# Attention rounds and expert steps written out with constant addresses, and two small products on column tiles

## The chip, the cores and the metric

The kernel runs on one core of one Trainium2 chip. The metric is the device time of one execution in microseconds (us). Durations and waits below come from one profiled execution on the hardware.

## The reference, cut to what matters

64 images become 144 tokens each (143 patches and a class token), D = 128. One attention block with 8 heads follows, then a mixture of 16 experts with 3 per token and a shared expert. Every head scores with all 128 channels, weighted by `mixing`, and has a bias per key.

```python
q = x @ Wq.T; k = x @ Wk.T
v = (x @ Wv.T).reshape(b, l, h, dh).transpose(0, 2, 1, 3)
scores = jnp.einsum('bld,hd,bsd->bhls', q, mixing, k)
cb = jnp.einsum('bsd,hd->bhs', x, Wb)                    # key bias
probs = jax.nn.softmax((scores + cb[:, :, None, :]) / scale, axis=-1)
ctx = jnp.einsum('bhls,bhsd->bhld', probs, v)
h = h + ctx.transpose(0, 2, 1, 3).reshape(b, l, d) @ Wd.T + bd
...
hidden = _swiglu(jnp.einsum('td,efd->tef', xf, expert_gate_up))
expert_out = jnp.einsum('tef,edf->ted', hidden, expert_down)
out = shared_out + jnp.einsum('tk,tkd->td', gating, sel_out)
```

## The kernel before, in words

Activations lie with the 128 channels on partitions and the 64 x 144 = 9216 tokens in columns (`xn` normalized, `resid` the residual). Stages follow each other with a barrier between them: embedding and first norm, attention, second norm, routing, experts.

**Attention** (the function `tower`, L441 to L911) works on 32 pairs of images in 33 rounds. `rounds` (L530) writes the first three and the last four rounds out and runs the 26 between them in a loop of two rounds a turn, whose waits and columns are worked out in registers. Each engine has its own `one_round`, in an order written out by hand; semaphores tie them together. Round j holds, on TensorE (L693): the values of pair j (`values`, L629), the output product of pair j-2 (`project`, L638), the scores of pair j in six groups of three (`scores`, L647; image m, group g), between them the key bias of pair j+2 (`key_bias`, L622, one product of 8 rows for each image), the queries and keys of pair j+1; then the transposes of the probabilities of pair j-1 (`turn`, L661) and its contexts (`context`, L679). A query block of 144 rows is 128 plus 16, and the 16 last queries of the 8 heads make a ninth score tile. In the same way the 16 last keys of all heads are gathered in `rest_t`, and their values in `v_rest`, spread block by block (L870); one product of 128 columns (L684) adds them to all heads' contexts, and eight products of 32 columns (L688), four on each of the four column tiles of the array in turn, add the first 128 keys.

VectorE adds the bias and takes the maxima (`maxima`, L852, a custom instruction behind a memset of one element, L857), scales q for three heads (`head`, L846), spreads `v_rest`, adds the output to the residual, and copies part of the transposes out of PSUM. ScalarE takes the exponentials (L757) and copies v, q, k, the bias, transposes and contexts out of PSUM. GpSimd normalizes the probabilities and scales q for the other heads. SyncE writes the key bias to memory and reads it back, broadcast to 128 partitions (`spread_bias`, L541).

**Experts** (L1147 to the end) run in 6 steps of 1536 tokens. A step is a shared unit and the routed units that some token of the step has chosen, found at run time: a register `used` holds a bit for each expert, and each engine goes through sixteen `If`s (L1204), jumping over the code of unused experts. In these inputs each step has 8 routed units, so 54 units run. `over_steps` (L1193) writes step 0 and step 5 out and runs steps 1 to 4 in a loop (L1225). A unit has four tiles of 384 tokens: gate and up products (L1305 to L1307, three each for high and low parts), SiLU (L1365), the product with the token's gate (L1437), the hidden product (L1408), its high and low parts (L1379, L1267), and the down products (L1312 to L1314). The shared unit also splits the next step's tokens (L1425 on VectorE, L1262 on GpSimd) and stores the last step's result (L1403). SyncE loads each routed unit's gates, broadcast to 128 partitions, as two transfers of half a unit (L1241), as soon as one of two buffers is free.

Of the kernel before, what the change touches and what calls it, by code (L numbers as in the profile page):

```python
# [8 lines left out]
ALU = mybir.AluOpType  # L9
# [181 lines left out]
def tower(nc, xp, w_tok, cols, pos, wq, wk, wv_t, wd_t, gate_t, ebias, egu_t, ed_t, ident, centring, powers, out):  # L191
    LC = IMG_LOAD * NP
    outer = ExitStack()
    with outer:
# [20 lines left out]
        wb4 = sb("wb4", [D, H])  # L215
# [7 lines left out]
        with ExitStack() as ctx:  # L223
# [175 lines left out]
            def _(dve):  # L399
# [35 lines left out]
                dve.tensor_scalar(wb4[:, :], col_sb[:, 3 + H:3 + 2 * H], 0.25, None, ALU.mult)  # L435
# [11 lines left out]
        with ExitStack() as ctx:  # L447
# [9 lines left out]
            cb_sb = sb3("cb_sb", [H, 2, L])  # L457
# [13 lines left out]
            max_note = sb3("max_note", [1, 6])  # L471
# [57 lines left out]
            def rounds(eng, one_round):  # L529

                for j in range(3):
                    one_round(j, j % 2)
                with eng.Fori(1, PAIRS // 2 - 2) as i:
                    one_round(i * 2 + 1, 1)
                    one_round(i * 2 + 2, 0)
                for j in range(PAIRS - 3, PAIRS + 1):
                    one_round(j, j % 2)

            def has(j, lo, hi):

                return not isinstance(j, int) or lo <= j <= hi  # L541

            @block.sync
            def _(sp):
                def spread_bias(p, par):
                    fixed = isinstance(p, int)
                    stored_, out_ = p * 2 + 2, p * 16 + 16
                    in_, read_ = p * 48, (p - 1) * 6
                    if not fixed:
                        stored_, out_, in_, read_ = sp.snap(stored_), sp.snap(out_), sp.snap(in_), sp.snap(read_)  # L550
                    after(sp, bias_in, in_)
                    sp.wait_ge(cb_stored, stored_)
                    sp.dma_start(cb_dram.rearrange("m h l -> h m l"), cb_sb[:, :, :]).then_inc(cb_out, 16)
                    after(sp, max_ready, read_)
                    sp.wait_ge(cb_out, out_)
# [11 lines left out]
                rounds(sp, one_round)  # L567

            @block.gpsimd
            def _(pool):  # L570
# [37 lines left out]
                rounds(pool, one_round)  # L608

            @block.tensor  # L610
            def _(pe):
                def queries(p):

                    pe.matmul(ps[:, 6, 0:PAIR], wq_t[:, :], xn[:, bass.ds(p * PAIR, PAIR)],
                              start=True, stop=True, skip_group_check=True).then_inc(q_ready, 1)

                def keys(p):

                    pe.matmul(ps[:, 7, 0:PAIR], wk_t[:, :], xn[:, bass.ds(p * PAIR, PAIR)],
                              start=True, stop=True, skip_group_check=True).then_inc(k_ready, 1)  # L620
# [877 lines left out]
```

## Time and profile before

| what | value |
|---|---|
| three runs | 1073.04, 1079.01, 1080.74 us; median 1079.01 |
| the profiled execution | 1076.34 us; its span, first to last instruction, 1074.6 us |
| PE busy (TensorE matmul) | 978.8 us, 91% of the span |
| DVE (VectorE), ACT (ScalarE), POOL (GpSimd) busy | 677.2, 655.7, 650.9 us |
| mean granted TensorE clock | 0.946 of full speed |

A busy share is a mean over stages that have different limits, so the reading goes stage by stage: a window of the trace gives each engine's busy time in that stretch, the timeline gives starts in order, and the idle time in brackets names what ended it. Matmuls are pipelined: a matmul's duration holds its drain, so what it costs the next one is the distance between starts. A float32 matmul of the program stands as two instructions (two passes) in the trace.

### The profile page before, as it was taken

To read this page: it belongs to the slowest core of one execution; us is meant where nothing else is said; L and a number is where in the kernel's file an instruction comes from. 1 tells how busy PE (TensorE), PEld (TensorE's weight loads), DVE (VectorE), ACT (ScalarE), POOL (GpSimd) and SP (SyncE) were. 2 spreads that over 40 slices of the span, in tenths; PEclk is the share of its full clock that TensorE was granted. 3 is DMA by queue.
4 is the path that set the end of the run, shared out by engine and by line. 5 is a ranking of instruction groups with operands and counts; after the bars stand their busy time and mean duration, and the time that the engine had idled before them with its cause. 6 is when DMAs were issued, how large, how long until landed. Compare 5 with 4: busy or idle time off the path is not lost. (4 is left out here: it accounts for less than half of the span.)

```text
span 1074.6 us, 25726 instructions
## 1 busy us (share of the span) xinstructions
PE 978.8 (91%) x6544; PEld 852.9 (79%) x6545; DVE 677.2 (63%) x2717; ACT 655.7 (61%) x2261; POOL 650.9 (61%) x662
## 2 busy tenths in 40 slices
PE   6999879999999999999978975899898998989997
PEld 4787658888888888888876951789897988978987
DVE  2555556666666666666653548667676666766766
ACT  1333458888887878888873341456564555746665
POOL 1444446666666666666664416757576665766666
PEclk9999979999999999999995875899999999999999
DMA  8776043333333333333303000233232332323332
GB/s 329 244 247 234 29 149 103 102 99 99 99 105 108 106 105 115 105 102 100 101 1 125 2 1 20 93 118 122 92 119 94 114 119 90 118 91 117 119 121 89
DMA packets 37236, 119.43 MB, mean 111 GB/s; under 512 B 4090, under 2 KB 15610, under 8 KB 32762
## 3 DMA queue, kind: packets, MB, share of 16 engines
q1 hardware_dynamic: 35096, 113.05, 31.5%
q10 hardware_dynamic: 2018, 5.13, 1.2%
q14 instruction: 91, 0.75, 0.3%
q8 instruction: 31, 0.51, 0.2%
HBM read 112.56 MB, written 5.60 MB: 110 GB/s over the span
## 5 line engine op out<-in xcount | busy, mean ns | idle before, releaser
L1267 POOL TENSOR_TENSOR hidden_lo<-hidden,hidden_hi 128x384 fp32r<-128x384 f32 x216 | 240.1, 1112 | 129.1 <-ACT hidden_hi L1379 127.2
L757 ACT ACTIVATE probs<-probs,neg_max 128x144 f32<-128x144 f32 x576 | 230.5, 402 | 16.4 <-DVE neg_max L859 14.6
L1437 DVE TENSOR_TENSOR silu<-silu,gates 128x384 f32<-128x384 f32 x192 | 122.8, 639 | 98.4 <-ACT silu L1365 43.3
L1379 ACT ACTIVATE hidden_hi<-hidden 128x384 fp32r<-128x384 f32 x216 | 113.3, 524 | 74.0 <-DVE hidden L1408 66.7
L1365 ACT ACTIVATE silu<-g_ps 128x384 f32<-128x384 f32 x216 | 105.5, 488 | 85.0 <-PE g_ps L1307 83.6
L859 DVE CUSTOM_DVE_ANT_0 probs<-attn_ps,bias 128x144 f32<-128x144 f32 x512 | 130.9, 302 | 33.5 <-issue 33.4
L657 PEld LDWEIGHTS attn_ps<-k_sb,y 128*128 128x128 f32 x1024 | 139.5, 192 | 9.7
L657 PE MATMUL attn_ps<-k_sb,y 128*128 128x144 f32 x1024 | 142.4, 288 | 0.0
L598 POOL TENSOR_TENSOR probs<-probs,inv_sum 128x1152 f32<-128x1152 f32 x64 | 135.3, 2115 | 0.0
L1408 DVE TENSOR_TENSOR hidden<-silu,u_ps 128x384 f32<-128x384 f32 x216 | 119.5, 553 | 14.5 <-PE u_ps L1307 2.8
L364 PE MATMUL emb_ps<-patches,wt_sb 128*128 128x286 f32 x384 | 100.3, 412 | 10.4 <-DMA patches<-xp 10.4
L757 ACT ACTIVATION_READ_ACCUMULATOR probs<-probs,neg_max 128x1 f32 x576 | 108.3, 188 | 0.0
L596 POOL TENSOR_TENSOR rest<-probs,inv_sum 128x144 f32<-128x144 f32 x64 | 27.7, 433 | 129.4 <-DVE inv_sum L844 129.4
L364 PEld LDWEIGHTS emb_ps<-patches,wt_sb 128*128 128x128 f32 x384 | 74.3, 194 | 30.6 <-issue 10.0
L584 POOL TENSOR_TENSOR y<-q_sb,mix 128x720 f32<-128x720 f32 x64 | 87.7, 1392 | 11.1 <-ACT q_sb L766 11.1
L1305 PE MATMUL u_ps<-f_hi,gu_hi 128*128 (+1 forms) x216 | 76.8, 355 | 18.3 <-DVE hidden L1408 17.3
L1305 PE MATMUL g_ps<-f_hi,gu_hi 128*128 (+1 forms) x216 | 76.2, 353 | 13.5 <-issue 6.8
L1307 PE MATMUL g_ps<-f_hi,gu_lo 128*128 (+1 forms) x216 | 74.3, 344 | 0.0
L1306 PE MATMUL g_ps<-f_lo,gu_hi 128*128 (+1 forms) x216 | 74.1, 343 | 0.0
L1306 PE MATMUL u_ps<-f_lo,gu_hi 128*128 (+1 forms) x216 | 74.0, 342 | 0.0
L1307 PE MATMUL u_ps<-f_hi,gu_lo 128*128 (+1 forms) x216 | 73.9, 342 | 0.0
L670 PE MATMUL attn_ps<-eye,probs 128*128 128x128 f32 x512 | 68.3, 277 | 3.5 <-POOL last_rest L601 3.5
(181 smaller groups left out, 2198.2 us busy)
## 6 DMA issues: line engine op xcount, KB each, us to landing
bias<-cb_dram SPq DMA_DIRECT2D x32, 1152.0 KB
gates<-gates_dram SPq DMA_DIRECT2D x96, 384.0 KB, 3.9
patches<-xp SPq DMA_DIRECT2D x32, 858.0 KB, 4.5
bias_rest<-cb_dram SPq DMA_DIRECT2D x64, 72.0 KB
out<-resid ACTq DMA_DIRECT2D x6, 768.0 KB, 3.8
gu_raw<-egu_t SPq DMA_DIRECT2D x1, 2176.0 KB, 8.2
down_raw<-ed_t SPq DMA_DIRECT2D x1, 1088.0 KB, 10.4
gates_dram<-gate_t_sb SPq DMA_DIRECT2D x18, 32.0 KB
```

The lines of the kernel that those rows point to most:

```text
L364: mm = pe.matmul(emb_ps[:, n % 2, 0:LC], wt_sb[:, k, :], patches[:, n % RAW, k, :], start=(k == 0), stop=(k == PK - 1))
L598: pool.tensor_tensor(probs[:, par, m, :, 0:LM], probs[:, par, m, :, 0:LM], inv.broadcast_to([128, QT, LM]), ALU.mult)
L657: mm = pe.matmul(ps[:, 3 * m + g, bass.ts(t % 3, L)], of, k_sb[:, par, m, :], start=True, stop=True, skip_group_check=True)
L757: a = act.activation(probs[:, par, m, t, :], probs[:, par, m, t, :], ACT.Exp, bias=neg_max[:, par, m, t:t + 1], scale=-1.0, accum_out=row_ ...
L859: a = dve.tensor_tensor_reduce(probs[:, par, m, t, :], ps[:, 3 * m + g, bass.ts(t % 3, L)], bias[:, par, m, t, :] if t < H else bias_rest[ ...
L1267: pool.tensor_tensor(hidden_lo[:, s, :], hidden[:, s % 2, :], hidden_hi[:, s, :].bitcast(F32), ALU.subtract).then_inc(hidden_split, 1)
L1305: pe.matmul(out_, gu_hi[:, e, w:w + D], hi, start=True, stop=False)
L1306: pe.matmul(out_, gu_hi[:, e, w:w + D], lo, start=False, stop=False)
L1307: pe.matmul(out_, gu_lo[:, e, w:w + D], hi, start=False, stop=True).then_inc(ready, 1)
L1379: act.activation(hidden_hi[:, s, :], hidden[:, s % 2, :], ACT.Identity).then_inc(hidden_high, 1)
L1408: dve.tensor_tensor(hidden[:, s % 2, :], silu[:, s % 2, :], u_ps[:, s % 2, 0:XC], ALU.mult).then_inc(hidden_ready, 1)
L1437: dve.tensor_tensor(silu[:, s % 2, :], silu[:, s % 2, :], gates[:, bass.ds(b + s * XC, XC)], ALU.mult).then_inc(gates_free if last else ga ...
```

## The change

Every attention round and every expert step is written out, with constant columns and waits. On TensorE the last keys' product and the key bias take 32 columns of the array each; the key bias of both images is one pair on two column tiles, stored by one copy, and its second place ahead of the keys is gone. The output product stands behind the first two score groups. The first 128 tokens of the values are read from `xn` itself, so one of two copies on VectorE is gone; VectorE spreads `v_rest` behind the first maxima and adds the output behind the second; the memsets of one element are gone. A routed unit's gates come in one transfer.

```diff
-            def rounds(eng, one_round):
-                for j in range(3):
+            def rounds(one_round):
+                for j in range(PAIRS + 1):
                     one_round(j, j % 2)
-                with eng.Fori(1, PAIRS // 2 - 2) as i:
-                    one_round(i * 2 + 1, 1)
-                    one_round(i * 2 + 2, 0)
-                for j in range(PAIRS - 3, PAIRS + 1):
-                    one_round(j, j % 2)
...
-                def key_bias(p, m):
-                    pe.matmul(ps[0:H, 6 + m, PAIR:PAIR + L], wb4[:, :], xn[:, bass.ds(p * PAIR + m * L, L)],
-                              start=True, stop=True, skip_group_check=True).then_inc(cb_ready, 1)
+                def key_bias(p):
+                    for m in range(2):
+                        mm = pe.matmul(ps[32 * m:32 * m + 32, 6, PAIR:PAIR + L], wb4[:, :],
+                                       xn[:, p * PAIR + m * L:p * PAIR + (m + 1) * L],
+                                       start=True, stop=True, skip_group_check=True)
+                    mm.then_inc(cb_ready, 1)
...
-                    out_ = ps[:, 3 * m + 2, CTX_AT:CTX_AT + L]
-                    pe.matmul(out_, v_rest[:, par, m, :, :].rearrange("p h c -> p (h c)"), rest_t[:, m, :],
-                              start=True, stop=False, skip_group_check=True)
+                    for q in range(4):
+                        pe.matmul(ps[32 * q:32 * q + 32, 3 * m + 2, CTX_AT:CTX_AT + L],
+                                  v_rest[:, par, m, 2 * q:2 * q + 2, :].rearrange("p h c -> p (h c)"), rest_t[:, m, :],
+                                  start=True, stop=False, skip_group_check=True)
...
                 def one_round(j, par):
                     if has(j, 0, PAIRS - 1):
                         values(j)
+                        scores(j, par, 0, 0)
+                        scores(j, par, 0, 1)
                     if has(j, 2, PAIRS):
                         project(j - 2)
-                    if has(j, 0, PAIRS - 1):
-                        scores(j, par, 0, 0)
-                        scores(j, par, 0, 1)
...
-                    dve.tensor_scalar(x_st[:, 0, :, :], by_image[:, :, 0:LM], 1.0, None, ALU.mult)
...
-                    dve.memset(max_note[:, 3 * m + g:3 * m + g + 1], 0.0)
...
-                    for half in range(2):
-                        part = bass.ts(half, XT // 2)
-                        sp.wait_ge(gates_in[half], r * 16 + 16)
-                        sp.dma_start(gates[:, bass.ds(b + half * (XT // 2), XT // 2)],
-                                     gates_dram[bass.ds(i, 1), e - 1, part].partition_broadcast(D)
-                                     ).then_inc(gates_in[half], 16)
+                    sp.wait_ge(gates_in, r * 16 + 16)
+                    sp.dma_start(gates[:, bass.ds(b, XT)], gates_dram[i:i + 1, e - 1, :].partition_broadcast(D)
+                                 ).then_inc(gates_in, 16)
...
-                load_used(0)
-                shared_unit(0)
-                routed_units(0)
-                with eng.Fori(1, XSTEPS - 1) as i:
-                    later_step(i)
-                later_step(XSTEPS - 1)
+                for i in range(XSTEPS):
+                    load_used(i)
+                    shared_unit(i)
+                    routed_units(i)
```

On TensorE, at the end of a round and the start of the next (`rest_t` and `v_rest` are the last keys and their values, `probs_t` and `v` the first 128, in brackets the semaphores waited for), a looped round of before reads:

```order
L527 REGISTER_ALU [waits t_stored_s,t_stored_v]
L684 MATMUL attn_ps<-rest_t,v_rest 128x144 [waits t_stored_v]
L688 MATMUL attn_ps<-probs_t,v 32x144 x8
L527 REGISTER_ALU [waits t_stored_s]
L684 MATMUL attn_ps<-rest_t,v_rest 128x144 [waits t_stored_s,t_stored_v]
L688 MATMUL attn_ps<-probs_t,v 32x144 x8
L631 REGISTER_ALU [waits q_copied,x_copied]
L634 MATMUL attn_ps<-wv_sb,x_st 128x128 [waits y_by_v]
L634 MATMUL attn_ps<-wv_sb,x_st 128x128 x3
L640 REGISTER_ALU
L645 MATMUL attn_ps<-ctx_sb,wd_sb 128x288 [waits ctx_stored,cb_stored]
```

And the changed kernel there:

```order
L681 MATMUL attn_ps<-rest_t,v_rest 32x144 [waits t_stored_v,t_stored_s]
L681 MATMUL attn_ps<-rest_t,v_rest 32x144 x3
L686 MATMUL attn_ps<-probs_t,v 32x144 x8
L681 MATMUL attn_ps<-rest_t,v_rest 32x144 [waits t_stored_s,t_stored_v]
L681 MATMUL attn_ps<-rest_t,v_rest 32x144 x3
L686 MATMUL attn_ps<-probs_t,v 32x144 x8
L627 MATMUL attn_ps<-wv_sb,xn 128x128 [waits y_by_v,q_copied,x_copied]
L627 MATMUL attn_ps<-wv_sb,xn 128x128
L630 MATMUL attn_ps<-wv_sb,x_st 128x128 x2
```

The product of 128 columns became four of 32, so that from the first `rest_t` product to the values every product has 32 columns, and the register work between them is gone.

Later in the same round on TensorE, around the key bias (`wb`), the queries (`wq_t`) and the keys (`wk_t`), before:

```order
L624 ISA [waits v_rest_stored,v_stored]
L624 MATMUL attn_ps<-xn,wb 8x144
L614 MATMUL attn_ps<-xn,wq_t 128x288
L653 REGISTER_ALU
L657 MATMUL attn_ps<-k_sb,y 128x144 [waits y_by_p]
L657 MATMUL attn_ps<-k_sb,y 128x144
L657 MATMUL attn_ps<-k_sb,y_rest 128x144
L624 ISA [waits added]
L624 MATMUL attn_ps<-xn,wb 8x144
L619 MATMUL attn_ps<-xn,wk_t 128x288
```

And now, with the output product ahead of it:

```order
L637 MATMUL attn_ps<-ctx_sb,wd_sb 128x288 [waits ctx_stored,k_stored]
L616 MATMUL attn_ps<-xn,wb 32x144 [waits v_rest_stored,v_stored]
L616 MATMUL attn_ps<-xn,wb 32x144
L605 MATMUL attn_ps<-xn,wq_t 128x288
L654 MATMUL attn_ps<-k_sb,y 128x144 [waits ctx_stored,y_by_p]
L654 MATMUL attn_ps<-k_sb,y 128x144
L654 MATMUL attn_ps<-k_sb,y_rest 128x144
L610 MATMUL attn_ps<-xn,wk_t 128x288 [waits added]
```

Two places of narrow products in a round became one; it still waits for the spread of `v_rest`.

That spread stands on VectorE, at the start of a round, before in this order (L831 and L832 copy tokens, L870 spreads, L839 adds the output, L859 is the first of the maxima):

```order
L831 ISA [waits v_ready]
L831 TENSOR_SCALAR x_st<-xn 128x256
L832 ISA
L832 TENSOR_SCALAR x_st<-xn 128x256
L870 TENSOR_TENSOR v_rest<-attn_ps,head_of 128x256 [waits v_stored]
L839 ISA [waits o_ready]
L839 SCALAR_TENSOR_TENSOR resid<-attn_ps,col_sb,resid 128x288
L855 ISA
L856 ISA [waits bias_in]
L857 MEMSET max_note 1x1 [waits scores_ready]
L859 ISA probs,neg_max<-attn_ps,bias 128x144
```

And now:

```order
L822 TENSOR_SCALAR x_st<-xn 128x256 [waits v_ready]
L848 ISA probs,neg_max<-attn_ps,bias 128x144 [waits scores_ready,bias_in]
L848 ISA neg_max 128x1
L848 ISA probs,neg_max<-attn_ps,bias 128x144
L848 ISA neg_max 128x1
L848 ISA probs,neg_max<-attn_ps,bias 128x144
L848 ISA neg_max 128x1
L855 TENSOR_TENSOR v_rest<-attn_ps,head_of 128x256 [waits v_stored]
```

The first maxima moved ahead of the spread, and with them the wait for the first scores.

## Rows read from the trace of the kernel before

**Rows 1.** Windows: length, busy us (instructions) by engine, clock, DMA share, GB/s
```profile
300.00:400.00 100.00, 98.00 (x865) 83.24 (x863) 68.84 (x437) 82.36 (x373) 69.26 (x71) 1.00 0.29 94
...
779.33:804.53 25.20, 25.12 (x145) 24.80 (x145) 17.95 (x33) 18.35 (x41) 18.84 (x17) 1.00 0.39 127
```

**Rows 2.** Timeline of PE in one looped round: start, us, instruction, count, idle before
```profile
311.29 1.15 PE L634 MATMUL attn_ps<-wv_sb,x_st 128*128 128x128 f32 x8
312.28 0.65 PE L645 MATMUL attn_ps<-ctx_sb,wd_sb 128*128 128x288 f32 x2
312.76 1.63 PE L657 MATMUL attn_ps<-k_sb,y 128*128 128x144 f32 x12
314.33 0.41 PE L624 MATMUL attn_ps<-xn,wb 128*8 x2
314.67 0.75 PE L614 MATMUL attn_ps<-xn,wq_t 128*128 x2
315.26 0.65 PE L657 MATMUL attn_ps<-k_sb,y 128*128 128x144 f32 x4
...
316.09 0.41 PE L624 MATMUL attn_ps<-xn,wb 128*8 x2
...
322.16 0.51 PE L684 MATMUL attn_ps<-rest_t,v_rest 128*128 128x144 f32 x2 [0.29 <-DVE rest_t L744]
322.61 0.70 PE L688 MATMUL attn_ps<-probs_t,v 128*32 128x144 f32 x16
323.23 0.51 PE L684 MATMUL attn_ps<-rest_t,v_rest 128*128 128x144 f32 x2
...
324.30 1.16 PE L634 MATMUL attn_ps<-wv_sb,x_st 128*128 128x128 f32 x8
```

**Rows 3.** Timeline of DVE in the same round
```profile
312.59 0.29 DVE L831 TENSOR_SCALAR x_st<-xn 128x256 f32 x1 [2.97 <-PE attn_ps L634]
...
317.96 0.30 DVE L859 CUSTOM_DVE_ANT_0 probs<-attn_ps,bias 128x144 f32<-128x144 f32 x1 [0.56 <-issue]
...
321.81 0.30 DVE L744 COPY rest_t<-attn_ps 128x144 f32<-128x144 f32 x1
```

**Rows 4.** Timeline of PE: the first values product of two rounds that are written out
```profile
520.03 0.38 PE L634 MATMUL attn_ps<-wv_sb,x_st 128*128 128x128 f32 x1
...
533.11 0.38 PE L634 MATMUL attn_ps<-wv_sb,x_st 128*128 128x128 f32 x1
```

**Rows 5.** Windows of the shared units of steps 1 to 4
```profile
739.03:747.36 8.33, 7.31 (x41) 6.74 (x40) 7.46 (x14) 4.62 (x11) 6.80 (x7) 1.00 0.27 96
804.53:816.37 11.84, 9.06 (x40) 8.03 (x40) 7.26 (x14) 4.18 (x11) 6.74 (x7) 0.86 0.20 69
872.83:884.03 11.20, 9.16 (x39) 8.21 (x40) 7.30 (x14) 4.18 (x11) 6.77 (x7) 0.85 0.24 73
939.44:950.32 10.88, 7.86 (x40) 6.66 (x40) 7.33 (x14) 4.08 (x11) 6.80 (x7) 1.00 0.25 75
```

**Rows 6.** Waits of the experts' stage: waiting line, releaser, us in total, times, longest
```profile
DVE resid L1403 <- issue: 11.9, 3, 4.5
```

**Rows 7.** Windows of the first four routed units of steps 0 to 5
```profile
683.18:714.07 30.89, 26.93 (x145) 24.67 (x145) 19.94 (x32) 16.09 (x39) 19.78 (x19) 1.00 0.26 86
747.36:779.33 31.97, 28.15 (x145) 26.49 (x146) 20.21 (x31) 16.23 (x39) 18.71 (x18) 0.95 0.29 102
816.37:847.64 31.27, 28.14 (x145) 26.54 (x145) 20.22 (x31) 16.23 (x39) 18.75 (x18) 0.95 0.30 102
884.03:914.25 30.22, 26.80 (x145) 24.91 (x146) 19.69 (x31) 16.12 (x39) 18.61 (x18) 1.00 0.30 106
950.32:981.20 30.88, 28.03 (x145) 26.45 (x145) 19.41 (x31) 16.21 (x39) 19.01 (x18) 0.94 0.29 104
1012.92:1041.57 28.65, 26.68 (x145) 24.78 (x145) 18.98 (x30) 16.13 (x39) 16.70 (x16) 1.00 0.33 110
```

**Rows 8.** The transfers of half a unit's gates, from issue to landing
```profile
DMA to landing us min/median/max: 3.3/3.9/5.2
```

More of the change, by code:

```diff
@@ L566, in _ @@
                 spread_bias(1, 1)
-                rounds(sp, one_round)
+                rounds(one_round)
             @block.gpsimd
@@ L607, in _ @@
                 pool.wait_ge(masks_ready, 2)
-                rounds(pool, one_round)
+                rounds(one_round)
             @block.tensor
@@ L653, in scores @@
                         pe.wait_ge(y_by_p, j * 2 + 2)
+                    if g == 2:
+                        after(pe, ctx_stored, (j - 2) * 2 + m + 1)
+                    else:
+                        if j >= 2:
+                            t_stored_after(pe, j - 2, m, g)
                     for t in range(3 * g, 3 * g + 3):
@@ L722, in one_round @@
                             context(j - 1, 1 - par, m)
-                for p in range(2):
-                    for m in range(2):
-                        after(pe, cb_stored, p * 2)
-                        key_bias(p, m)
-                pe.wait_ge(cb_stored, 4)
+                key_bias(0)
+                pe.wait_ge(cb_stored, 1)
+                key_bias(1)
                 queries(0)
@@ L731, in _ @@
                 pe.wait_ge(masks_ready, 2)
-                rounds(pe, one_round)
+                rounds(one_round)
                 project(PAIRS - 1)
@@ L785, in one_round @@
                 def one_round(j, par):
+                    if has(j, 2, PAIRS):
+                        store_context(j - 2, 1)
                     if has(j, 1, PAIRS):
@@ L815, in one_round @@
                         store_context(j - 1, 0)
-                        store_context(j - 1, 1)
-                for p in range(2):
-                    for m in range(2):
-                        store_cb(p, m)
+                store_cb(0)
+                act.wait_ge(q_ready, 1)
+                store_cb(1)
                 copy_q(0)
@@ L823, in _ @@
                 act.wait_ge(v_zero, 1)
-                rounds(act, one_round)
+                rounds(one_round)
+                store_context(PAIRS - 1, 1)
             @block.vector
@@ L880, in one_round @@
                     if has(j, 0, PAIRS - 1):
-                        maxima(j, par, 0, 1)
                         maxima(j, par, 0, 2)
@@ L910, in _ @@
                     head(0, 0, h)
-                rounds(dve, one_round)
+                rounds(one_round)
                 add_output(PAIRS - 1)
@@ L1270, in shared_unit @@
                 def shared_unit(i):
-                    base = 0 if isinstance(i, int) and i == 0 else pool.snap(tiles)
+                    base = 0 if i == 0 else pool.snap(tiles)
                     for s in range(XN):
@@ L1323, in unit @@
                 def unit(i, e):
-                    first = isinstance(i, int) and i == 0 and e == 0
+                    first = i == 0 and e == 0
                     base = 0 if first else pe.snap(tiles)
@@ L1353, in unit @@
                 def unit(i, e):
-                    first = isinstance(i, int) and i == 0 and e == 0
+                    first = i == 0 and e == 0
                     base = 0 if first else act.snap(tiles)
@@ L1411, in shared_unit @@
                 def shared_unit(i):
-                    first = isinstance(i, int) and i == 0
+                    first = i == 0
                     base = 0 if first else dve.snap(tiles)
```

109 lines of the change are left out of this document (48 added, 61 removed).

## The prediction, made before the changed kernel was timed

> **What bounds the kernel now.** I read the busy windows by stage first, since the page's mean mixes them, then one attention round engine by engine, then the experts' units. In attention TensorE is busy 98 us of 100 and ScalarE 82, VectorE 69 [rows 1]: the reader is to see that TensorE sets the round, and that ScalarE is next. A round takes 13.0 us, from 311.29 to 324.30 [rows 2]. TensorE waits in it at one place only, 0.29 us for VectorE's copy of `rest_t` ahead of the contexts. VectorE is idle 2.97 us for the values and 0.56 us for the first scores of image 1 [rows 3]; from those scores (317.96) to the end of `rest_t` (321.81 + 0.30) it works 4.15 us without a break. So the chain of a round is: contexts, values, half the scores, key bias, queries, keys on TensorE, then 4.15 us on VectorE, then contexts again. What TensorE saves ahead of the scores of image 1 shortens the round one for one.
>
> In the experts' stage TensorE is full where routed units follow each other (25.12 of 25.20 us for four units, 6.3 us each [rows 1]), and not at the start of a step: the shared unit takes 8.33 us in step 1 but 10.88 to 11.84 in steps 2 to 4 [rows 5], and the first four routed units take 28.65 to 31.97 instead of 25.2 [rows 7].
>
> **Contexts.** From the first `rest_t` product to the values: 322.16 to 324.30, 2.14 us for two images [rows 2]. One image is 0.45 (the product of 128 columns) and 0.62 (the eight of 32 columns). A pass over 288 columns takes 0.24 us (output product: 0.48 for two [rows 2]), one over 144 then 0.12. The eight products are two sets of four column tiles with two passes each: 4 x 0.12 = 0.49, so a set's four products run at once, and 0.13 is left for the change of tile width. Now an image is three such sets, 3 x 0.245 = 0.73, and only one change of width is left, behind both: 2 x 0.73 + 0.13 = 1.60, which is 0.54 less a round. No row shows `rest_t` products on column tiles. Bounds: if the four ran one after the other, 4 x 0.245 = 0.98 in place of 0.45, 1.06 more a round; if the extra set hid wholly, 2 x 0.49 + 0.13 = 1.11, or 1.03 less. I take 0.54, by the nearest row, since the eight products have the same shape and the same moving columns.
>
> **Key bias.** Twelve score passes take 1.57 us to the key bias (312.76 to 314.33) where 12 x 0.122 is 1.47: 0.10 for the change. The key bias takes 0.34 for 0.24 of passes, and the queries behind it 0.59 where the output product of the same size took 0.48 [rows 2]. One place costs 0.34 + 0.10 + 0.11 = 0.55. There are two in a round (314.33, 316.09) and one stays, with both images' products at once on two tiles: 0.55 less. If the two ran in turn, 0.24 of that is lost; if the remaining place got cheaper, at most the 0.21 of changes more.
>
> **New waits.** The spread of `v_rest` stands behind the first maxima now, and the key bias still waits for it. From the start of the values TensorE is ready for it after 0.99 (values) + 12 x 0.12 (scores) + 0.48 (output product) = 2.9 us, and 0.1 later with the change of width [rows 2]. On VectorE the first three scores are there after 0.99 + 6 x 0.12 and some 0.2 of drain, 1.9; three maxima of 0.30 take 0.9 at most and the spread about as long as the copy at L831, 0.29 [rows 3]: 3.1. So the wait is 0 to 0.15 us; I take the middle, 0.07. Behind it on TensorE stand the queries, for which ScalarE and both halves of the next round's scaling wait, but these have slack in ScalarE's and GpSimd's row. Without that cover it would cost the whole 0.9 of the maxima. The added score waits name work of a round ago: nothing. The copy of tokens and the memsets leave VectorE where it idles (2.97): nothing, and nothing lost. One copy of key bias less frees ScalarE a little, off the chain.
>
> **Rounds written out.** A looped round takes 13.0 us; one that is written out, from 520.03 to 533.11, takes 13.08 [rows 4]. I take nothing. Bounds: a gain of some 0.1, and a loss of one code stall a round, 11.9 / 3 = 4.0 us, by the wait of VectorE at the loop's turn [rows 6].
>
> Sum for attention: contexts 32 x 0.54 = 17.3, key bias 30 x 0.55 = 16.5, wait 30 x 0.07 = 2: 32 us less. A round then takes 12.0.
>
> **Expert steps.** VectorE idles three times at L1403, up to 4.5 us, and no semaphore ended it [rows 6]: the loop turns back three times, at the starts of steps 2, 3 and 4, the three long shared units. Step 1 is reached from the code above it without a jump and takes 8.33, with VectorE busy 7.46 of it. Written out, steps 2 to 4 are reached like step 1: 11.84 + 11.20 + 10.88 - 3 x 8.33 = 8.9 us less. In two of them the mean granted clock was 0.86 and 0.85 [rows 5], so part of TensorE's work ran at 1.2 GHz after the stall; that part goes with it. The first four routed units hold jumps over unused experts, which stay. Looped they take 31.97, 31.27, 30.22, 30.88, mean 31.1; written out 30.89 and 28.65, mean 29.8 [rows 7]. Steps 1 to 4 could gain 4 x 1.3 = 5.2; up to 9.8 if all were like step 5, and 3.5 lost if all were like step 1. I take half the mean, 2.6, as the two are no better known.
>
> The Trainium skill, page "Runtime: NRT & Kernel Launch", section "Instruction fetch mechanics", says that code is fetched ahead strictly in sequence, and that a taken branch out of the fetched part waits for its target. By that rule the long jumps over unused experts would stall as before, the 2.6 would be nothing, and the sum 1035.4; rows 5 and 6 agree with it for the loop's turn.
>
> **Gates.** Half a unit lands 3.3 to 5.2 us after its issue [rows 8]; the load starts when a buffer comes free, and its first use is a unit later, 6.3 us or more [rows 1]. With one transfer the first tile waits for all of it. If it moves at the rate of both halves together it lands within 5.8 us: nothing. If it takes as long as both in turn (7.8 at the median), VectorE waits 1.5 us in the four full-rate units of each step, 24 x 1.5 = 36 us. I take nothing, since the halves now overlap and the bytes are the same.
>
> **Sum.** 32 + 8.9 + 2.6 = 43.5. The profiled execution's own time is 1076.3 us (span 1074.6 and 1.7 around it), 0.25% under the median of 1079.0. 1076.3 - 43.5 = 1032.8, so 1033 us.
>
> **Rivals.**
> - Written-out steps stall as much at unused experts, or more, so that only half of the loop's turn comes back: 1076.3 - 32 = 1044. For it: written-out step 0 took 30.89, like the loop. Against it: the three waits of rows 6 have no other place. Chance 0.13.
> - ScalarE takes TensorE's place. It is busy 82% [rows 1], 10.7 us of 13.0, and the other 2.3 are waits, mostly for contexts. If these waits stay as long, a round is 12.8 and attention gives 30 x 0.25 = 7.5: 1076.3 - 7.5 - 11.5 = 1057. Against it: those waits are for TensorE's contexts and shrink with them. Chance 0.10. The Trainium skill, page "TensorEngine Tiling (Array Packing)", section "PSUM Bottleneck", says that tiles speed TensorE but not the copies out of PSUM, which may then bound; no row here shows it.
> - Slower: the written-out rounds run out of fetched code. One stall of 4.0 us a round [rows 6] on an engine of the chain is 33 x 4.0 = 132, so 1165; it decides from 43.5 / 33 = 1.3 us a round. Against it: written-out rounds at 13.08 [rows 4]. Chance 0.03.
> - The column tiles do not run together for these products, so the change doesn't do what it says: 32 x 1.06 = 34 more, key bias 30 x 0.31 = 9 less, wait 2 more, steps 11.5 less: 1092. Against it: rows 2 show the eight products together. Chance 0.01.
> - The gates come late: 1033 + 36 = 1069. Chance 0.03.
> - All bounds at their good end: contexts 33, key bias 16.5, steps 18: 1010; half way there, 1020. Chance 0.06.
>
> **How the numbers follow.** My forecast of 1033 has 0.64, with its own range of 1022 to 1043 (round 11.9 to 12.2, steps 6 to 15). The range of 1018 to 1051 leaves out ScalarE's case, the two slower ones and the late gates, 0.17. A change of 1% (11 us) is about what a measurement of this kernel can tell from none. Faster by more: 0.64 + 0.13 + 0.10 + 0.06 = 0.93. Within 1%: the late gates, 0.03. Slower: 0.03 + 0.01 = 0.04.
>
> **What would show it.** In the profile after: rounds at 12.0 us; from the first `rest_t` product to the values 1.6 us, with starts of the four products some ns apart; one key bias place of 0.34; VectorE still 4.15 us from image 1's scores to `rest_t`; shared units of steps 2 to 4 near 8.3 and no wait of VectorE at the store. Wrong would be: rounds over 12.4 with TensorE waiting for ScalarE's copies, code waits within rounds, `rest_t` products 0.25 us apart, or VectorE waiting for gates in the full-rate units.

## The result and the profile after

The changed kernel took 1026.8 us (median of four runs, 1025.3 to 1027.8) beside 1078.4 us for the kernel before: a ratio of 0.953 (95% interval [0.949, 0.957]; such brackets are the interval throughout). A second comparison (below) gave 1027.8 us beside 1070.0, 0.960 [0.957, 0.964]. The profiled execution took 1025.3 us (span 1023.5), 51.1 us of span less than before. Stage by stage, from the starts of the first products of each stage in the two traces (the last output product is taken at the second of its two passes):

| stage | before | after | change |
|---|---|---|---|
| up to the first values product | 143.05 | 141.26 | -1.8 |
| values of pair 0 to values of pair 31 (31 rounds) | 402.5 | 378.5 | -24.0 |
| from there to the last output product | 25.0 | 21.7 | -3.3 |
| from there to the first logits (second norm) | 64.5 | 56.5 | -8.0 |
| routing | 40.1 | 40.2 | 0.1 |
| experts, from the first product to the end | 399.4 | 385.4 | -14.0 |

One round on TensorE after (answers to [rows 2]; start, us, instruction, count, idle before):

```profile
299.63 0.71 PE L627 MATMUL attn_ps<-wv_sb,xn 128*128 128x128 f32 x4
...
300.62 1.64 PE L654 MATMUL attn_ps<-k_sb,y 128*128 128x144 f32 x12
302.10 0.65 PE L637 MATMUL attn_ps<-ctx_sb,wd_sb 128*128 128x288 f32 x2
302.93 0.44 PE L616 MATMUL attn_ps<-xn,wb 128*32 128x144 f32 x4 [0.18 <-DVE v_rest L855]
303.30 0.75 PE L605 MATMUL attn_ps<-xn,wq_t 128*128 128x288 f32 x2
303.88 0.65 PE L654 MATMUL attn_ps<-k_sb,y 128*128 128x144 f32 x4
...
304.62 0.65 PE L610 MATMUL attn_ps<-xn,wk_t 128*128 128x288 f32 x2
305.11 2.12 PE L654 MATMUL attn_ps<-k_sb,y 128*128 128x144 f32 x16
...
310.26 0.45 PE L681 MATMUL attn_ps<-rest_t,v_rest 128*32 128x144 f32 x8 [0.30 <-DVE rest_t L737]
...
310.99 0.46 PE L681 MATMUL attn_ps<-rest_t,v_rest 128*32 128x144 f32 x8
...
311.87 0.38 PE L627 MATMUL attn_ps<-wv_sb,xn 128*128 128x128 f32 x1
```

The round takes 12.24 us, not 12.0. The contexts take 1.61 us (310.26 to 311.87). TensorE is through with the output product and the change of width at 302.10 + 0.48 + 0.10 = 302.68, and the key bias starts at 302.93: 0.25 us of waiting. VectorE in the same round (answers to [rows 3]):

```profile
300.83 0.29 DVE L822 TENSOR_SCALAR x_st<-xn 128x256 f32<-128x256 f32 x1 [2.35 <-PE attn_ps L630]
301.67 0.31 DVE L848 CUSTOM_DVE_ANT_0 probs<-attn_ps,bias 128x144 f32<-128x144 f32 x1 [0.55 <-DMA bias_rest<-cb_dram]
...
302.36 0.42 DVE L855 TENSOR_TENSOR v_rest<-attn_ps,head_of 128x256 f32<-128x256 f32 x1
...
304.82 0.31 DVE L848 CUSTOM_DVE_ANT_0 probs<-attn_ps,bias 128x144 f32<-128x144 f32 x1 [0.81 <-PE attn_ps L654]
...
306.04 0.31 DVE L848 CUSTOM_DVE_ANT_0 probs<-attn_ps,bias 128x144 f32<-128x144 f32 x1
...
309.82 0.30 DVE L737 COPY rest_t<-attn_ps 128x144 f32<-128x144 f32 x1
```

The spread of `v_rest` ends at 302.78, and that is what the key bias waits for; it starts 0.15 us later. From the first maxima of image 1 (306.04) to the end of `rest_t` (310.12) VectorE works 4.08 us without a break, where before had 4.15. The waits of 150 to 515 us name both waits of TensorE (waiting line, releaser, us in total, times, longest):

```profile
PE attn_ps L681 <- DVE rest_t L737: 8.6, 29, 0.3
...
PE attn_ps L616 <- DVE v_rest L855: 6.0, 29, 0.7
```

The experts' stage in windows: the shared units of steps 2 to 4 (answer to [rows 5]), then the first four routed units of steps 1 to 4 (answer to [rows 7]):

```profile
761.81:769.74 7.93, 7.19 (x41) 6.62 (x40) 7.44 (x14) 4.58 (x11) 6.78 (x7) 1.00 0.31 101
826.45:834.49 8.04, 7.19 (x41) 6.63 (x40) 7.55 (x14) 4.58 (x11) 6.89 (x7) 1.00 0.32 107
891.14:899.07 7.93, 7.19 (x41) 6.63 (x40) 7.43 (x14) 4.59 (x11) 6.78 (x7) 1.00 0.28 103
...
708.34:736.83 28.49, 26.80 (x144) 24.83 (x145) 20.12 (x31) 16.10 (x39) 18.40 (x18) 1.00 0.31 113
769.74:801.48 31.74, 27.65 (x144) 26.30 (x145) 20.29 (x31) 16.34 (x39) 18.74 (x18) 0.95 0.28 103
834.49:866.21 31.72, 27.80 (x145) 26.51 (x146) 20.14 (x31) 16.43 (x40) 18.82 (x18) 0.95 0.27 101
899.07:927.87 28.80, 26.88 (x145) 24.80 (x145) 20.57 (x31) 16.10 (x39) 18.52 (x18) 1.00 0.30 113
```

The shared units are down to 8 us, at full clock. Of the first four routed units, steps 2 and 3 still take 31.7 us. There the second unit takes over 10 us, since TensorE stands still ahead of the third. The trace names nothing that it waited for (that is what "issue" means in these rows; TensorE in step 2):

```profile
783.23 0.34 PE L1291 MATMUL acc_ps<-hidden_hi,down_lo 128*128 128x384 f32 x1
786.99 0.68 PE L1282 MATMUL g_ps<-f_hi,gu_hi 128*128 128x384 f32 x1 [3.42 <-issue]
```

Code is fetched in that wait. Of the two queues that carry instructions, q8 moves packets of 16,384 bytes, and one of them starts 0.64 us into the wait (queues of 783.57 to 786.99; kind, packets, MB, share):

```profile
q8 instruction: 1, 0.02, 1.7%
```

The waits of this stage (answer to [rows 6]) and the gates' transfers (answer to [rows 8]):

```profile
PE g_ps L1282 <- issue: 12.6, 13, 3.4
DVE silu L1414 <- DMA gates<-gates_dram: 8.8, 3, 4.4
...
DVE resid L1380 <- issue: 1.9, 5, 0.4
```

```profile
DMA to landing us min/median/max: 3.7/4.2/5.8
```

VectorE's three long waits at the store are gone. A unit's gates land after 4.2 us at the median, 5.8 at most, hardly later than half of them before. VectorE's two long waits put down to the gates are not late gates: the one that ends at 853.98 follows TensorE's standstill in step 3, and the one that ends at 978.87 comes 6.8 us after the last landing.

The second norm runs the same instructions in both kernels, and yet it took 8 us less. Windows from the last output product to the first logits, after and then before (the column ahead of the last two is the mean granted clock):

```profile
541.45:597.96 56.51, 50.90 (x333) 45.39 (x331) 27.22 (x53) 21.70 (x44) 24.05 (x18) 0.85 0.16 60
```

```profile
570.59:635.07 64.48, 58.84 (x333) 52.56 (x331) 27.60 (x53) 21.70 (x44) 24.20 (x18) 0.70 0.14 52
```

The granted clock was 0.85 after and 0.70 before: less of that stretch ran at 1.2 instead of 2.4 GHz.

### The profile page after: what moved, and what is told of

Same layout as the page of the kernel before. It is cut to its first block and busy times, and to the rows that moved or that the text cites. A ratio compares the mean times of both kernels' runs of the same rounds, so it can differ in the third digit from the quotient of the medians.

```text
span 1023.5 us, 24488 instructions
## 1 busy us (share of the span) xinstructions
PE 930.8 (91%) x6928; PEld 833.2 (81%) x6928; DVE 671.1 (66%) x2493; ACT 649.9 (63%) x2228; POOL 648.8 (63%) x660
## 5 line engine op out<-in xcount | busy, mean ns | idle before, releaser
L1414 DVE TENSOR_TENSOR silu<-silu,gates 128x384 f32<-128x384 f32 x192 | 127.0, 662 | 90.6 <-ACT silu L1342 56.1
L654 PEld LDWEIGHTS attn_ps<-k_sb,y 128*128 128x128 f32 x1024 | 136.9, 191 | 6.6
L750 ACT ACTIVATION_READ_ACCUMULATOR probs<-probs,neg_max 128x1 f32 x576 | 112.6, 195 | 0.0
L1282 PE MATMUL g_ps<-f_hi,gu_hi 128*128 128x384 f32 x216 | 75.3, 349 | 18.9 <-issue 12.6
L1282 PE MATMUL u_ps<-f_hi,gu_hi 128*128 128x384 f32 x216 | 75.7, 351 | 4.2 <-DVE hidden L1385 2.5
L1283 PE MATMUL u_ps<-f_lo,gu_hi 128*128 128x384 f32 x216 | 73.1, 339 | 0.9 <-issue 0.9
L1284 PE MATMUL g_ps<-f_hi,gu_lo 128*128 128x384 f32 x216 | 73.3, 339 | 0.0
L1283 PE MATMUL g_ps<-f_lo,gu_hi 128*128 128x384 f32 x216 | 73.2, 339 | 0.0
L1284 PE MATMUL u_ps<-f_hi,gu_lo 128*128 128x384 f32 x216 | 73.0, 338 | 0.0
```

The source lines that it names most:

```text
L654: mm = pe.matmul(ps[:, 3 * m + g, bass.ts(t % 3, L)], of, k_sb[:, par, m, :], start=True, stop=True, skip_group_check=True)
L750: a = act.activation(probs[:, par, m, t, :], probs[:, par, m, t, :], ACT.Exp, bias=neg_max[:, par, m, t:t + 1], scale=-1.0, accum_out=row_ ...
L1282: pe.matmul(out_, gu_hi[:, e, w:w + D], hi, start=True, stop=False)
L1283: pe.matmul(out_, gu_hi[:, e, w:w + D], lo, start=False, stop=False)
L1284: pe.matmul(out_, gu_lo[:, e, w:w + D], hi, start=False, stop=True).then_inc(ready, 1)
L1414: dve.tensor_tensor(silu[:, s % 2, :], silu[:, s % 2, :], gates[:, bass.ds(b + s * XC, XC)], ALU.mult).then_inc(gates_free if last else ga ...
```

## The experiments

Ratios are to the kernel before, run beside each. Those runs of before spread from 1062.7 to 1081.5 us with their mean granted clock: all at 0.957 or more took at most 1068.6 us, all at 0.950 or less 1070.7 or more. So stages of the traces weigh more here than totals.

**The wait for `v_rest`** (spread_first).

```diff
+                        rest_values(j, par)
                         maxima(j, par, 0, 0)
-                        rest_values(j, par)
                         maxima(j, par, 0, 1)
```

> The changed kernel, with one step of VectorE put back: the spread of v_rest stands ahead of the first maxima again. Theory (the round came out at 12.24 us instead of 12.0 because TensorE waits 0.25 us for that spread ahead of the key bias: TensorE is ready at 302.10 + 0.48 + 0.10 = 302.68, the key bias starts at 302.93): the wait goes, a round takes 12.0 us, 30 rounds give 7.5 us, so about 1019 us, ratio to the kernel before 0.945; VectorE's wait for the third scores of image 0 falls from 0.81 to about 0.56 us. Rival 1 (the wait only moves, since VectorE's chain from the third scores on is full): rounds stay at 12.24, ratio 0.953. Rival 2 (the maxima come 0.3 us later and ScalarE's exponentials with them, and ScalarE sets the round): rounds above 12.24, ratio above 0.953.

Measured: 1017.6 us, 0.951 [0.943, 0.958]; rounds 11.99 us, the first to the last values 370.3 us instead of 378.5. On TensorE the key bias follows the output product without a wait:

```profile
298.56 0.65 PE L637 MATMUL attn_ps<-ctx_sb,wd_sb 128*128 128x288 f32 x2
299.14 0.44 PE L616 MATMUL attn_ps<-xn,wb 128*32 128x144 f32 x4
```

The theory stands by the rounds: the moved spread cost the change 8 us, and both rivals fall. The ratio alone would not tell, since before took 1071.2 us beside this kernel and its interval holds 0.953.

**The contexts** (rest_full_width). The four products of L681 became one of 128 columns again:

```diff
-                    for q in range(4):
-                        pe.matmul(ps[32 * q:32 * q + 32, 3 * m + 2, CTX_AT:CTX_AT + L],
-                                  v_rest[:, par, m, 2 * q:2 * q + 2, :].rearrange("p h c -> p (h c)"), rest_t[:, m, :],
+                    pe.matmul(ps[:, 3 * m + 2, CTX_AT:CTX_AT + L],
+                              v_rest[:, par, m, :, :].rearrange("p h c -> p (h c)"), rest_t[:, m, :],
```

> The changed kernel, with the last keys' product of 128 columns again in place of the four of 32. Theory (prediction's term of 0.54 us a round for it): from the first rest_t product to the values 2.14 us again instead of 1.61, a round 12.24 + 0.53 = 12.77 us, 32 times 0.53 = 17 us more than the changed kernel: about 1044 us, ratio 0.968. Rival (VectorE's chain hides it, as the contexts wait for rest_t anyway): rounds stay at 12.24 us and the ratio at 0.953.

Measured: 1045.2 us, 0.976 [0.968, 0.984]; rounds 12.74 us, and the contexts, from the first `rest_t` product to the values, 2.11 us:

```profile
303.81 0.48 PE L680 MATMUL attn_ps<-rest_t,v_rest 128*128 128x144 f32 x2 [0.30 <-DVE rest_t L736]
...
304.85 0.51 PE L680 MATMUL attn_ps<-rest_t,v_rest 128*128 128x144 f32 x2
...
305.92 0.71 PE L627 MATMUL attn_ps<-wv_sb,xn 128*128 128x128 f32 x4
```

0.50 us a round: nothing hides it.

**The key bias at two places again** (key_bias_two_places), one product of 32 columns and one copy at each:

```diff
-                            key_bias(j + 2)
+                            key_bias(j + 2, 0)
...
                         after(pe, added, j - 1)
+                        if has(j, 0, PAIRS - 3):
+                            key_bias(j + 2, 1)
                         keys(j + 1)
```

> The changed kernel, with the key bias of the two images at two places of a round again (one product of 32 columns ahead of the queries, one ahead of the keys, a copy for each). Theory (prediction's 0.55 us for a place: 0.34 of its own, 0.10 and 0.11 for the changes of tile width): the place that stays gets 0.12 shorter, the new one costs 0.34 to 0.37 and 0.2 for the changes, so the scores of image 1 come 0.3 to 0.45 us later and a round takes 12.55 to 12.7 us: 30 times that is 9 to 14 us more, ratio 0.961 to 0.966 where the changed kernel has 0.953. Rival (VectorE sets the round from the third scores of image 0 on, so that a place ahead of the keys is hidden): rounds under 12.35 us, under 3.5 us more.

Measured: 1044.3 us, 0.973 [0.969, 0.978]; rounds 12.76 us, 0.52 more, a little above the range of the theory. The place that stayed did not get 0.12 shorter:

```profile
309.99 0.40 PE L614 MATMUL attn_ps<-xn,wb 128*32 128x144 f32 x2 [0.18 <-DVE v_rest L863]
310.32 0.75 PE L605 MATMUL attn_ps<-xn,wq_t 128*128 128x288 f32 x2
...
311.40 0.41 PE L652 MATMUL attn_ps<-k_sb,y_rest 128*128 128x144 f32 x2
311.74 0.43 PE L614 MATMUL attn_ps<-xn,wb 128*32 128x144 f32 x2
312.10 0.75 PE L610 MATMUL attn_ps<-xn,wk_t 128*128 128x288 f32 x2
312.69 1.51 PE L652 MATMUL attn_ps<-k_sb,y 128*128 128x144 f32 x11
```

One image's product holds the place for 0.33 us (309.99 to 310.32), and both images' products together 0.37 (302.93 to 303.30 above). The second tile costs 0.04 us, the place all the rest: 0.36 of its own, 0.10 ahead of it (the product before takes 0.34 instead of 0.24) and 0.10 behind (the keys take 0.59 instead of 0.49).

**Rounds written out alone**, in the kernel before:

```diff
-                with eng.Fori(1, PAIRS // 2 - 2) as i:
-                    one_round(i * 2 + 1, 1)
-                    one_round(i * 2 + 2, 0)
...
+                for j in range(PAIRS + 1):
+                    one_round(j, j % 2)
```

> The kernel before, with its attention rounds written out and nothing else changed. Theory (prediction: writing out costs and gives nothing in the rounds): rounds stay at 13.0 to 13.1 us, the time within 0.4% of before, unless the clock granted between attention and experts differs, which was worth 8 us between the two traces. Rival 1 (the loop's register work cost something, bound 0.1 us a round): 3 us less, ratio 0.997. Rival 2 (code runs out): some rounds longer by 2 to 4 us with an engine idle for nothing the trace shows, ratio above 1.01.

Measured: 1067.3 us, 0.997 [0.993, 1.000]; rounds 13.08 us where before has 13.02 at the median. Code is fetched in these rounds (queues of 215 to 515 us; kind, packets, MB, share), where before shows no such packet in that stretch, and no engine waits for it:

```profile
q8 instruction: 21, 0.34, 0.4%
q14 instruction: 21, 0.17, 0.2%
```

Writing out is free here, no more. The ratio is the one of rival 1, but its rounds did not get shorter: the 4 us stand in the experts' stage of this kernel, which has the same code as before and took 395.3 us instead of 399.4.

**Steps looped again** (steps_looped), with attention and gates as changed:

```diff
-                for i in range(XSTEPS):
-                    load_used(i)
...
+                with eng.Fori(1, XSTEPS - 1) as i:
+                    later_step(i)
+                later_step(XSTEPS - 1)
```

> The changed kernel, with the expert steps 1 to 4 in a loop again; attention and the single transfer of gates stay. Theory (prediction's 8.9 us for three loop turns and 2.6 for the first four units; the two traces gave 14.1 between the first expert product and the end): VectorE's waits at the store come back three times with 3 to 4.5 us each, shared units of steps 2 to 4 take near 11 us, and the kernel takes 10 to 14 us more than the changed one: 1037 to 1041 us, ratio 0.962 to 0.966. Rival (the experts' gain came from the single transfer of gates, not from the loop): no more than 4 us longer, ratio up to 0.957. The stage between attention and experts, which gained 8.3 us unforeseen, should stay as short as in the changed kernel (57 us from the last output product to the first logits) if that gain came with the attention's end, and go back to 65 us if it came with the experts' code.

Measured: 1036.8 us, 0.968 [0.960, 0.975]; experts 393.5 us instead of 385.4. The long waits at the store are back, and the shared units of steps 2 to 4 take 35.4 instead of 23.9 us:

```profile
DVE resid L1389 <- issue: 13.6, 4, 4.7
```

```profile
767.16:778.58 11.42, 9.15 (x40) 8.20 (x40) 7.17 (x14) 4.13 (x10) 6.75 (x7) 0.85 0.20 72
832.51:843.80 11.29, 9.16 (x39) 8.21 (x40) 7.21 (x14) 4.17 (x11) 6.72 (x7) 0.85 0.20 73
897.81:910.46 12.65, 10.12 (x40) 9.48 (x41) 7.95 (x14) 4.17 (x11) 7.44 (x8) 0.73 0.23 84
...
778.58:806.79 28.21, 26.79 (x145) 24.89 (x146) 19.52 (x31) 16.16 (x39) 18.54 (x18) 1.00 0.30 113
```

So the loop's turns cost 11.5 us. But the last row, the first four routed units of step 2, is 3.5 us shorter than when written out: the written-out code pays part of it back at another jump. The stage as a whole is 8.1 us longer: 11.5 at the turns, less 7.5 in the first four units of steps 1 to 4, and most of the rest in the last four units of steps 0 to 3, 25.6 to 25.8 us here and 24.96 when written out. The second norm took 61.2 us here, with the attention and norm of the kernel that had 56.5, so 4.7 of its 8 us can be lost again with the changed rounds in place.

**Gates in two transfers again** (gates_in_halves).

> The changed kernel, with a routed unit's gates loaded as two transfers of half a unit again. Theory (prediction: the single transfer gives and costs nothing): from the first expert product to the end 385 us as in the changed kernel, ratio to the kernel before within 0.003 of the changed kernel's, units in a row 6.24 us. Rival 1 (the single transfer saved the waits that the trace of before put down to the gates, 34.9 us in 37 waits against 8.8 in 3): 3 us or more longer, 388 us and up. Rival 2 (late gates cost a little in the single transfer): some units of 6.75 or 6.95 us in the second half of a step become 6.24, 1 to 2 us less.

Measured: 1033.8 us, 0.964 [0.958, 0.969]; experts 389.1 us, units in a row 6.24. Rival 1's figure is met, but not by its cause: VectorE's waits put down to the gates are 7.8 us in 20, the longest 0.8. The long ones of before, 3.9 to 4.7 us at the third unit of steps 0 to 4, were not for late gates either: in step 2 that wait ended at 835.37, and both halves of this unit's gates, issued at 824.28 and 824.86 as VectorE had left their buffer, had landed by 828.94. The 3.7 us lie mostly in step 3, where TensorE's wait for nothing was 3.67 instead of 3.21 us and the mean granted clock behind it lower. Whether the single transfer gives something stays open; 4.6 us more of this kernel's profile are the second norm again.

**Filling TensorE's waits ahead of the second norm** with products that nobody reads (tensor_kept_busy; the 8 at the start of the norm are not in these lines):

```diff
+                            if j == PAIRS and m == 1:
+                                fill(15)
...
+                fill(2)
                 project(PAIRS - 1)
+                fill(3)
```

> The changed kernel, with products that nobody reads added on TensorE where it waits between attention and the second norm: 15 ahead of the last image's transposes, 2 ahead of and 3 behind the last output product, 8 at the start of the norm stage. They change no output. Theory (the unforeseen 8.3 us of the second norm came from the granted clock: before ran 27.3 and 13.6 us of that stretch in half clock, the changed kernel 3.4 and 13.7 in a row behind TensorE's waits): half clock in the tail and at the start of the norm stage goes or gets shorter, and from the last round's values to the first logits it takes 71 to 75 us instead of 78.2, 3 to 7 us less in all. Rival (half clock there does not come from TensorE's waits): the same half-clock rows, 78 us or longer by the added products.

Measured: 1032.2 us, 0.963 [0.959, 0.968]; 77.0 us from the last values to the first logits, outside the theory's 71 to 75. In the tail it holds: the clock was 1.00 and the stretch 20.3 instead of 21.7 us. In the norm it falls: half clock came there as well, and the stage was no shorter (56.7 us with the 8 added products, 56.5 without).

```profile
519.60:539.89 20.29, 19.69 (x231) 18.70 (x228) 9.17 (x50) 14.21 (x63) 10.12 (x11) 1.00 0.01 2
539.89:596.57 56.68, 52.70 (x355) 47.84 (x353) 28.54 (x53) 21.69 (x44) 23.98 (x18) 0.88 0.16 60
```

The kernel got slower in the experts, 390.4 us: units of 10 us in steps 0, 1, 4 and 5 and none in 2 and 3. The added products had moved TensorE's code.

**The third head's scaling later on VectorE**, on top of spread_first. Two versions: behind the copy of `rest_t` of image 0 (spread_first_head_later), and behind all copies (head_behind_copies, shown):

```diff
                         store_t(dve, j - 1, 0, 0)
-                    if has(j, 0, PAIRS - 2):
-                        head(j + 1, 1 - par, 2)
-                    if has(j, 1, PAIRS):
                         store_t(dve, j - 1, 0, 2)
                         store_t(dve, j - 1, 1, 1)
+                    if has(j, 0, PAIRS - 2):
+                        head(j + 1, 1 - par, 2)
```

> The kernel spread_first (11.99 us a round), and on VectorE the scaling of the third head moved behind the copy of rest_t of image 0. Theory (rest_t stands at the end of an unbroken row of VectorE of 4.2 us, and the contexts wait 0.30 us for it; the scaling of 0.43 us in that row is needed only by the next round's values): the contexts start when TensorE is through with the transposes, 0.2 to 0.3 us earlier, a round takes 11.7 to 11.8 us, 32 rounds give 6 to 9 us: about 1010 us, ratio 0.941 to 0.945. Rival 1 (the copy for image 1 or ScalarE's copies take the wait over): rounds at 11.9 to 12.0, no gain over spread_first. Rival 2 (the next round's values wait for the head): rounds over 12.0.

> The changed kernel with the spread of v_rest ahead of the first maxima and the third head's scaling behind all of VectorE's copies of transposes. Theory (in spread_first_head_later TensorE still lost 0.16 us between the two images' contexts, because the copy for image 1 came behind the scaling): contexts take 1.63 instead of 1.79 us, a round 11.65 instead of 11.80 us, 32 rounds give 5 us: about 1010 us. Rival (the next round's values wait for the third head, which now ends 0.4 to 0.6 us later): rounds at 11.8 us or more.

Measured: 11.80 us a round and 1014.6 us, 0.945 [0.941, 0.950]; then 11.62 us and 1008.6 us, 0.943 [0.938, 0.948]. TensorE no longer waits for `rest_t`, so that the round is its own work: from 200 to 400 us of the second kernel it is busy throughout.

**The changed kernel again.**

> The changed kernel, not edited, in more rounds beside the kernel before. Theory (the 51 us of the first comparison hold some 8 us of the granted clock in the second norm, which falls in other places from run to run): rounds 12.24 us and experts 385 us again; its times spread over 1025 to 1033 us with the granted clock, and the ratio to before comes out between 0.953 and 0.960. Rival (the second norm is always as short in the changed kernel): all times within 1025 to 1028 us and the ratio as in the first comparison.

Measured: 1027.8 us (1026.1 to 1030.9), 0.960 [0.957, 0.964], at the edge of the theory's ratios. The spread is wider than the rival's and narrower than the theory's; rounds (12.24), experts (384.8) and second norm (56.5) are as in the first profile. The ratio moved because before took 1070.0 us here.

**TensorE's code moved**, on top of head_behind_copies, by 14 or 7 products in the 3.5 us wait of the last round:

> The kernel head_behind_copies with 14 products that nobody reads, in the last attention round where TensorE waits 3.5 us for GpSimd; they move all of TensorE's later code and change no output. Theory (where TensorE waits for nothing the trace shows at the start of a step's third routed unit, 3.3 us in steps 2 and 3 and in other steps in tensor_kept_busy, it waits for code behind a jump over unused experts, and where that falls depends on the code's place): the units of 10 us stand in other steps than 2 and 3, or there are more or fewer of them; the experts' stage then takes 378 to 391 us. Rival (the place of the jumps in the data decides, not the code's place): units of 10 us in steps 2 and 3 again, 385 us.

> As code_moved_14, with 7 such products. Theory: again another pattern of units of 10 us, or the one of code_moved_14; the experts' stage 378 to 391 us. Rival: units of 10 us in steps 2 and 3, 385 us.

Measured: 1007.6 us, 0.940 [0.936, 0.945], and 1003.5 us, 0.937 [0.932, 0.941]. The steps whose second routed unit, by the starts of its first gate product and the next unit's, took 9.7 us or more:

| kernel | such steps | experts, us |
|---|---|---|
| changed, changed again, head_behind_copies | 2, 3 | 385.4, 384.8, 384.5 |
| 7 products ahead | 2, 5 | 384.0 |
| 14 products ahead | 1, 2, 5 | 387.5 |
| tensor_kept_busy | 0, 1, 4, 5 | 390.4 |

The data and the jumps are the same in all; TensorE's code differs by the added products alone. The kernel with 7 of them is the fastest of this study. The theory stands: at that jump, over four unused experts, TensorE waits for code, and moving the code can move the wait to other steps. That it is code is seen in the traces: TensorE stands still for 2.8 to 3.7 us at this place 27 times in thirteen traces, and each time one q8 packet of instructions starts within 0.7 us of the start of the wait. Not every move shifts it: in rest_full_width, which has 192 products fewer in its rounds, and in key_bias_two_places the wait stayed in steps 2 and 3.

## Why the prediction came out

The time of 1033 us was 6 us too long. Behind it stand terms that held, three that did not, and one that was left out, with errors in both directions. That the number came so near is partly luck: attention gave 6.5 us less than forecast, and the granted clock, which the forecast left out, 11.6 us more. Without the clock the sum would have been 1036.8 us, still in the range.

- **Contexts, 0.54 us a round:** held. 1.61 us in the trace where 1.60 was forecast; 0.50 by putting the product of 128 columns back.
- **Key bias, 0.55:** held. 0.52 by putting the second place back. Its bound "if the two ran in turn" did not come: the second tile costs 0.04 us.
- **New wait for `v_rest`, taken at 0.07, bounded at 0.15:** failed. It is 0.25 us. The first maxima started 2.04 us after the values where 1.9 was put, the three took 0.69 and not 0.9, and the spread took 0.42 and not the 0.29 of a copy. These errors nearly cancel: the spread ended 3.15 us after the values' start, where 3.1 was put. What the sum lacked is the 0.15 us from its end to the start of the key bias; and the middle that was taken, 0.07, lies under the 0.1 that its own two ends give. The spread's duration stood in the trace of before:

```profile
313.44 0.42 DVE L870 TENSOR_TENSOR v_rest<-attn_ps,head_of 128x256 f32<-128x256 f32 x1 [0.35 <-ACT v L791]
```

  The wait cost 8 us of the 32 forecast for attention, and 11.99 us is the round without it.
- **Rounds written out, nothing:** held, 0.06 us a round.
- **Loop turns, 8.9 us:** right in kind, too small: 11.5 us by the experiment, 10.0 between the first two traces, as the shared units came to 8.0 and not to step 1's 8.33.
- **First four routed units, 2.6 us less:** failed. Against the looped steps with the same gates, steps 2 and 3 are 3.5 us longer each (31.74 to 28.21 in step 2), step 4 is 0.6 longer and step 1 the same: a loss of 7.5 us and no gain. The first two traces show 3.6 us less over four steps, near the 2.6 by luck, since the looped code of before stalled too, on VectorE: its third routed unit of step 2 took 9.6 us with a wait of VectorE of 3.99, and 6.9 in the kernel with only the rounds written out, which moved that code and changed nothing in it. The term has no sign of its own: it goes with the code's place. The rival of stalling steps had the mechanism, and was paid for by the shared units. The Trainium skill, page "Runtime: NRT & Kernel Launch", section "Instruction fetch mechanics", says that a taken branch whose target is not among the fetched pages forces a fetch before execution goes on; the 3.42 us of TensorE ahead of a third routed unit agree, and so do the packet of instructions in each such wait and the waits' moving with the code.
- **Gates, nothing:** no late gates in the rows of units that follow each other (6.24 us); a small gain is neither shown nor excluded.
- **Left out altogether:** the granted clock outside the changed stages, 8.0 us in the second norm and, by subtraction, some 3.6 at the two ends of attention (1.8 ahead of the rounds, and of the 3.3 behind them what two rounds at 0.77 less leave; the mean clock there was 0.97 and 0.82 before, 0.98 and 0.92 after). In fourteen traces that norm, from its first product to the first logits, took 60.9 us at a mean clock of 0.71 (twice), 57.9 to 58.4 at 0.76 and 0.77 (three), 55.5 to 55.6 at 0.79 and 0.80 (four), 53.2 to 53.4 at 0.84 and 0.87 (five). The instructions of the stage are the same, but for the 8 added products of tensor_kept_busy. Both traces with the old attention took 60.9, and all twelve with the changed rounds less, so part of the gain may belong to the change; that is not shown. What puts the half-clock stretches where they fall stays open: filling the waits ahead did not settle it.

So attention gave 25.5 us (24.0 and twice 0.77) where 32 were forecast, the experts 14.0 where 11.5 were, and the clock 11.6 where none was: 51.1 in all, for 43.5. ScalarE did not take the bound: it was busy 85.6 of 100 us in rounds of 12.24, and 11.62 were reached. The base also matters: before ran at 1070 to 1074 us in three other comparisons. Beside 1070.0 the change is worth 42 us, beside 1078.4 it is 52.

## What to carry to other kernels

Cost a new wait from the rows of exactly the instructions in front of it, each by the distance to the next start, add the step from one engine to the other (0.15 us here), and check the order that avoids it: swapping one line took 8 us out of the rounds, and putting off work that only the next round needs another 11 (370.3 to 359.3). Narrow products are cheap on TensorE when they stand together: a second column tile cost 0.04 us, a second place 0.52. Writing loops out removed the wait at the turn (11.5 us for three), but left jumps over skipped code, whose waits can move with an edit ahead of them, so compare stages and not totals when a few us matter.

## What the hardware showed beyond what was expected

- One stage with unchanged instructions took 53.2 to 60.9 us, longer as its mean granted clock fell from 0.84 to 0.71.
- Adding 7, 14 or 28 short products ahead of the experts changed which steps wait about 3 us for code; the stage ranged from 384.0 to 390.4 us. An instruction packet of 16,384 bytes took about 1 us, and TensorE went on some 2 us after its end (in step 2 of the changed kernel 784.21 to 785.15, then 786.99).
- After such a wait the 384-column products start 0.32 us apart instead of 0.17 for some 3 us: the granted clock of that stretch is half, 1.2 GHz.
